# A fused audio tower on one core: the down weights in another order, one raw buffer used three times, their loads ahead of row releases

## The chip, the cores and the metric

The kernel runs on one core of a Trainium2 chip as one launch. The metric is the device time in microseconds (us) of that core, from start to end. The engines are named as in the profile: PE is TensorE (matmul), PEld its weight load, DVE is VectorE, ACT is ScalarE, POOL is GpSimd, and SP is SyncE, whose queue issues most of the transfers. "SPq" marks an instruction that issues a transfer on SP's queue.

## The reference, cut to what matters

The input is 16 sequences of 4000 samples. Each is cut into 250 tokens, embedded to 256 channels by a small network, given one single-head attention layer, then one transformer layer with 16 heads of 16 channels and rotary positions, and last a mixture of 8 experts, of which each token takes the best 2. The down weights `Wd` (8 experts x 512 x 256) belong to the experts:

```python
g = jnp.einsum('td,edf->etf', flat, Wg)
u = jnp.einsum('td,edf->etf', flat, Wu)
a = jax.nn.silu(g) * u
o = jnp.einsum('etf,efd->etd', a, Wd)
moe_out = jnp.einsum('te,etd->td', w, o).reshape(b, s, d)
```

## The kernel before

Three large stages follow one another. The first embeds the tokens of all sequences. The second runs all attention, sequence by sequence, as a software pipeline. The third is the experts: the tokens, sorted by expert into rows of a buffer in HBM (`x_rows`), are taken in 70 tiles of 128 rows through up and down projections.

**The pipeline (lines 352 to 366).** B = 16 sequences, so they are numbered 0 to 15 and LAST is 15. Each engine has a hand-written `step(m1, k0, k1, k2, k3)`, called for k from -3 to 16 with the sequences k-1 to k+3; k from 2 to 12 is a hardware loop, the rest is unrolled. A call with a sequence outside 0 to 15 does nothing, so the last steps thin out. The letters of the parts are stages of one sequence: `a_` the first attention, `b_` the projections to queries, keys and values with rotary positions, `z_` scores, maxima, exponentials and weighted values of the 16 heads, `c_` output projection, second norm, routing to experts and the scatter of the rows. The order in which an engine takes these parts is the order written in its `step`, and every hand-over between engines is a semaphore.

**The z stage.** PE makes the scores of 12 units (`z_scores`, lines L708 and L712), DVE takes their maxima (`z_maxima`, L1487), and the maxima are transposed and copied to `mxT` (`z_copy_max`, L1504). [...] Then PE makes the scores again with the maxima taken off (`z_shift`, L734 and L737), ACT takes the exponentials (`z_exps`, L1057), and PE weighs the values (L750). Two banks serve each of the two rounds of scores, so PE is never more than two units ahead of DVE or ACT.

**The down weights.** Each of the 8 experts' 512 x 256 down weights is split into a high and a low half-precision part. `load_down(n)` on SP (L458) brings the n-th of them (512 KB) into a raw buffer, `d_first_part` on ACT (L1094) makes the high part WDH, and `d_second_part` on DVE (L1516) the low part WDL. `DOWN` says which expert is the n-th. All this happens while sequence 15 is in the pipeline, in places of the `step`s, and in buffers that the pipeline no longer needs: `DRAW` names four of them (two on the attention's normed input `xn` and what follows it, one on the rotary buffer `t12`, one on the query stacks `qst`). WDL lies over buffers of the pipeline too, which is why DVE's second parts wait for `b_qkv` and `b_vz`. PE waits for all 8 only in the experts (`d_split`).

**SP's order around it.** In its loop SP does for each sequence c: `shift_rows(c + 1)`, `keep_h2(c)` (a store of the residual rows to HBM, L429), `free_h2(c)`. The last waits until the four scatters of sequence c's rows by POOL (`c_scatter`, L1831) have landed, and then tells DVE that the buffer `h2` may be written again (`c_residual`, L1557). SP is one queue: what stands behind a wait is not issued before it ends. The lines that say this order are

```python
load_down(0)
load_down(1)
shift_rows(LAST - 1)
keep_h2(LAST - 2)
load_down(2)
```

and they come after the loop's `free_h2(12)`.

## Time and profile before

| | |
|---|---|
| median of 3 runs | 1039.54 us (1039.18 to 1039.93) |
| profiled execution | 1038.92 us, its span 1037.1 us |
| mean granted TensorE clock | 0.936 of full |
| PE busy | 910.5 us (88%) |
| DVE, ACT, POOL busy | 696.1 (67%), 524.9 (51%), 329.2 us (32%) |
| the chain that ended last | PE 76%, DVE 8%, DMA 6%, ACT 4% |
| PE busy from 420 to 520 us | 96.1 of 100 us |
| PE busy from 580 to 660 us | 50.8 of 80 us |

The span is the time between the first and the last instruction of the profiled execution; the device time holds 1.8 us around it. Busy shares are sums over a stage or the whole. The chain that ended last follows the last instruction back through what released it; only what stands on it sets the time. The last two rows of the table are from the busy time of each engine in stretches: the middle of the pipeline, and its last steps, in which the down weights are prepared.

### The profile page before, as it was taken

How to read it: one execution, taken by the hardware profiler on the slowest of the kernel's cores; microseconds unless marked ns; L12 is line 12 of the kernel's file. 1: busy time of each engine (PE TensorE's matmuls, PEld its weight loads, DVE VectorE, ACT ScalarE, POOL GpSimd, SP SyncE). 2: the span in 40 equal slices, each digit the busy share in tenths (PEclk: the TensorE clock that was granted, in tenths of full speed). 3: DMA queues.
4: the chain of work that ended last, by engine and by line, in shares of the span. 5: the costliest groups of instructions: out<-in, count | busy, mean ns of one | idle time of the engine just before them, and what ended most of it. 6: DMA issues, size and time to landing. Idle time of an engine off the chain costs nothing.

```text
span 1037.1 us, 22529 instructions
## 1 busy us (share of the span) xinstructions
PE 910.5 (88%) x6394; PEld 594.6 (57%) x6395; DVE 696.1 (67%) x1918; ACT 524.9 (51%) x1150; POOL 329.2 (32%) x519
## 2 busy tenths in 40 slices
PE   7999945899999999999899767199999999999950
PEld 2787834566666666666566433156666666666630
DVE  6789644789999999999898745444444454454425
ACT  3877522566666677677666545133333333333320
POOL 1000001234444444444344423223334334334330
PEclk7999976899999999999999878689999999999985
DMA  6322100001101110011111222323343333333439
GB/s 159 108 82 82 42 1 0 1 12 34 27 26 31 31 31 25 27 28 28 29 31 32 73 82 85 95 45 56 59 62 53 61 60 55 61 62 52 63 56 292
DMA packets 67926, 58.03 MB, mean 56 GB/s; under 512 B 25245, under 2 KB 59583, under 8 KB 67888
## 3 DMA queue, kind: packets, MB, share of 16 engines
q1 hardware_dynamic: 42440, 32.98, 12.1%
q0 software_dynamic: 18416, 17.96, 10.4%
q10 hardware_dynamic: 7032, 6.61, 2.0%
q8 instruction: 21, 0.34, 0.1%
q14 instruction: 17, 0.14, 0.0%
HBM read 29.76 MB, written 27.18 MB: 55 GB/s over the span
## 4 chain that ended last, share of the span: by engine, by line
PE 76%; DVE 8%; DMA 6%; ACT 4%; issue 3%; SPq 1%; POOL 1%; POOLq 0%; DVEq 0%; ACTq 0%
PE bank L876 17%; PE bank L891 9%; PE bank L564 6%; PE bank L604 4%; PE bank L712 4%; PE bank L750 3%; PE bank L737 3%; PE bank L734 3%; PE bank L677 3%; PE bank L883 3%; PE bank L708 3%; PE bank L630 2%; PE bank L775 2%; PE bank L759 2%; PE bank L793 2%
## 5 line engine op out<-in xcount | busy, mean ns | idle before, releaser
L876 PE MATMUL bank<-WH,pool 128*128 x560 | 190.9, 382 | 1.1 <-DVE pool L1702 1.1
L1715 DVE TENSOR_TENSOR pool<-bank,pool 128x256 f16<-128x256 f32 x140 | 52.9, 419 | 165.8 <-ACT pool L1148 163.4
L1487 DVE TENSOR_REDUCE pool<-bank 125x4 f32<-125x500 f32 x192 | 125.0, 673 | 12.4 <-PE bank L712 6.4
L1877 POOL DMA_INDIRECT h_rows<-pool x70 | 108.8, 1554 | 24.6 <-issue 24.6
L1057 ACT ACTIVATE pool<-bank 125x500 f32<-125x500 f32 x192 | 107.0, 614 | 10.4 <-PE bank L737 10.1
L876 PE MATMUL bank<-WL,pool 128*128 x280 | 106.9, 382 | 0.0
L891 PE MATMUL bank<-pool 128*128 x840 | 105.3, 274 | 1.8 <-DVE pool L1715 1.4
L1158 ACT ACTIVATE pool<-bank,pool 128x256 f32<-128x256 f32 x70 | 33.1, 473 | 124.8 <-PE bank L891 124.8
L891 PEld LDWEIGHTS bank<-pool 128*128 128x128 f16 x840 | 75.8, 97 | 35.5 <-issue 25.5
L1748 POOL TENSOR_TENSOR gate_p<-mhalf 1x1 f32<-1x1 f32 x134 | 26.4, 197 | 217.4 <-DMA h_rows<-pool 113.9
L1753 POOL TENSOR_TENSOR pool<-pool,mhalf 125x2 f32<-125x2 f32 x32 | 27.7, 865 | 209.8 <-DVE pool L1370 209.8
L564 PE MATMUL bank<-pool 128*128 128x256 f16 x768 | 90.5, 275 | 0.9 <-DVE pool L1312 0.9
L1148 ACT ACTIVATE pool<-bank 128x256 f16<-128x256 f32 x140 | 46.1, 381 | 78.1 <-PE bank L883 78.1
L876 PEld LDWEIGHTS bank<-WH,pool 128*128 128x128 f16 x560 | 55.1, 98 | 53.0 <-issue 3.4
L1831 POOL DMA_INDIRECT x_rows<-pool x64 | 78.1, 1221 | 20.1 <-issue 20.1
L564 PEld LDWEIGHTS bank<-pool 128*128 128x128 f16 x768 | 75.1, 99 | 14.6 <-DVE pool L1312 1.5
L712 PE MATMUL bank<-pool 128*128 128x250 f16 x384 | 74.6, 276 | 3.5 <-ACT pool L1048 2.0
L737 PE MATMUL bank<-pool 128*128 128x500 f16 x192 | 73.6, 397 | 0.4 <-ACT pool L1057 0.2
L994 ACT ACTIVATE pool<-bank,bqk 128x250 f16<-128x250 f32 x64 | 26.5, 465 | 67.8 <-PE bank L604 67.8
L712 PEld LDWEIGHTS bank<-pool 128*128 128x128 f16 x384 | 36.8, 100 | 39.8 <-ACT pool L1048 14.5
L734 PE MATMUL bank<-maskkb,identb 125*128 125x500 bf16 x128 | 50.4, 394 | 9.6 <-DMA pool<-pool 8.1
L708 PE MATMUL bank<-maskqb,identb 125*128 125x500 bf16 x128 | 49.8, 389 | 7.3 <-DVE pool L1487 7.2
(262 smaller groups left out, 2003.1 us busy)
## 6 DMA issues: line engine op xcount, KB each, us to landing
pool<-x_rows SPq DMA_DIRECT2D x70, 128.0 KB, 2.3
pool<-in_L_ffn_Wg SPq DMA_DIRECT2D x16, 256.0 KB, 2.7
pool<-in_L_ffn_Wu SPq DMA_DIRECT2D x16, 256.0 KB, 3.0
pool<-in_L_ffn_Wd SPq DMA_DIRECT2D x8, 512.0 KB, 4.7
h_rows<-pool SPq DMA_DIRECT2D x16, 250.0 KB
pool<-h_rows SPq DMA_DIRECT2D x8, 448.0 KB
out<-pool ACTq DMA_DIRECT2D x8, 448.0 KB
pool<-x_rows SPq DMA_DIRECT2D x70, 6.0 KB, 1.6
```

Of the source, the lines that this page charges most:

```text
L564: mm(o, hp[par][:, at:at + FULL], wp[:, m, :], start=(m == 0 and n == 0), stop=False)
L708: mm(flat(o), identb[0:T, :], maskqb[0:T, :].unsqueeze(1).to_broadcast([T, REP, T]), start=True, stop=False, skip_group_check=True)
L712: last = mm(o[:, j], QTs[:, (2 * two + j) * QT + t], KTs[:, g * QT + k:(g + 2) * QT:QT, 0:T], start=(t != k), stop=True, skip_group_check= ...
L734: mm(o, identb[0:T, :], maskkb[0:T, :].unsqueeze(1).to_broadcast([T, REP, T]), start=True, stop=False)
L737: mm(o, KTs[:, ORDER.index(g) * QT + k], QTs[:, pair * QT + t:(pair + REP) * QT:QT, 0:T], start=(t != k), stop=True).then_inc(s["b_st_ps"], 1)
L876: last = mm(bank((G, U)[which], (F,)), xp[:, c], flat(wp[:, ds(e, 1), c, F * which:F * (which + 1)]), start=(c == 0 and n == 0), stop=(c = ...
L891: last = mm(bank(Y, (D,)), ap[:, c], flat(wp[:, ds(e, 1), c, :]), start=(c == 0 and n == 0), stop=(c == FC - 1 and n == 2))
L1057: A(PT[n // NKV % 2][0:T, n % NKV], bank(RING[n % 2], (REP * T,), parts=T), ACT.Exp, scale=float(HD) ** -0.5).then_inc(s["b_exp"], 1)
L1487: V.tensor_reduce(heads_, bank(RING[n % 2], (2, 2, T), parts=T), AX.X, ALU.max).then_inc(s["b_s_max"], 1)
L1715: last = V.tensor_tensor(gaTl[:, half], bank((3, 5)[n], (2, 128)), gaTh[:, half], ALU.subtract)
L1831: P.indirect_dma_start(out=x_rows, out_offset=bass.IndirectOffsetOnAxis(ap=dnow[0:T, k, t:t + 1], axis=0), in_=h2[0:T, t], in_offset=None) ...
L1877: P.indirect_dma_start(out=h2_rows, out_offset=bass.IndirectOffsetOnAxis(ap=meta[k].bitcast(i32)[:, NE:NE + 1], axis=0), in_=yo[par], in_o ...
```

## The change

The expert order becomes 4, 5, 2, 3, 6, 7, 0, 1. The raw buffers are taken in the order 0, 1, 2, 0, 2, 0, 3, 2, so the first serves the loads 0, 3 and 5, and the query stacks only load 6. On SP the loop is one turn shorter; its last turn stands written out, with `free_h2(12)` behind the loads 0 and 1, and the loads 2 to 5 stand ahead of `free_h2(13)`. The waits of the loads change with their buffers. ACT takes its first parts at other places of its `step`, and DVE its second parts.

```diff
-        DRAW = (pool[:, WDW // 2:WDW // 2 + FC * D], pool[:, WDW // 2 + FC * D:WDW // 2 + 2 * FC * D],
-                t12.rearrange("p t n -> p (t n)")[:, 0:FC * D], qst.bitcast(f32).rearrange("p h d -> p (h d)")[:, 0:FC * D])
-        draw = lambda n: DRAW[n if n < 4 else 2 + n % 2]
+        raw_d = (pool[:, WDW // 2:WDW // 2 + FC * D], pool[:, WDW // 2 + FC * D:WDW // 2 + 2 * FC * D],
+                 t12.rearrange("p t n -> p (t n)")[:, 0:FC * D], qst.bitcast(f32).rearrange("p h d -> p (h d)")[:, 0:FC * D])
+        draw = lambda n: raw_d[(0, 1, 2, 0, 2, 0, 3, 2)[n]]
...
-        DOWN = [4, 5, 6, 7, 0, 1, 2, 3]
+        DOWN = [4, 5, 2, 3, 6, 7, 0, 1]
...
-            with sp.Fori(0, B - 3) as c:
+            with sp.Fori(0, LAST - 3) as c:
...
                 if n == 2:
                     sp.wait_ge(s["b_stacks"], B)
-                    sp.wait_ge(s["b_vz"], B)
-                if n == 3:
+                if n >= 2:
+                    sp.wait_ge(s["d_high"], n - 1)
+                if n in (3, 4, 5, 7):
+                    sp.wait_ge(s["d_split"], {3: 1, 4: 3, 5: 4, 7: 5}[n])
+                if n == 6:
                     sp.wait_ge(s["b_T_ps"], B * STACKS)
-                if n >= 4:
-                    sp.wait_ge(s["d_split"], n - 1)
...
+            shift_rows(LAST - 2)
+            keep_h2(LAST - 3)
             load_down(0)
             load_down(1)
+            free_h2(LAST - 3)
             shift_rows(LAST - 1)
             keep_h2(LAST - 2)
             load_down(2)
-            free_h2(LAST - 2)
             load_down(3)
             load_down(4)
+            load_down(5)
+            free_h2(LAST - 2)
+            load_down(6)
             shift_rows(LAST)
             keep_h2(LAST - 1)
-            load_down(5)
-            load_down(6)
             load_down(7)
             free_h2(LAST - 1)
             keep_h2(LAST)
```

In ACT's `step`:

```diff
             def step(m1, k0, k1, k2, k3):
+                d_first_part(k1, 4)
                 z_copy_stack(k1, 2)
                 b_scale_qkv(k2, 0)
+                d_first_part(k1, 5)
                 c_copy_cx(k0)
-                d_first_part(k0, 7)
-                d_first_part(k1, 3)
+                d_first_part(k1, 6)
                 b_scale_qkv(k2, 1)
                 d_first_part(k2, 0, 1)
...
-                d_first_part(k1, 4)
...
                 z_exps(k1, 2, 3)
+                d_first_part(k2, 2)
                 a_exps(k3)
                 z_exps(k1, 4, 5)
-                d_first_part(k1, 5)
+                d_first_part(k1, 7)
                 c_route_exp(k0)
+                d_first_part(k2, 3)
                 z_exps(k1, 6, 7)
...
-                d_first_part(k1, 6)
                 z_copy_stack(k2, 0)
                 z_copy_stack(k2, 1)
-                d_first_part(k2, 2)
                 z_copy_context(k1, 1)
```

In DVE's second part and `step`:

```diff
-                    if n == 2:
+                    if n == 4:
                         dve.wait_ge(s["b_vz"], B)
+                    if n == 6:
+                        dve.wait_ge(s["d_split"], 6)
...
                 c_residual(m1)
-                d_second_part(k0, 3, 4)
+                d_second_part(k0, 4, 5)
...
                 d_second_part(k1, 0, 1)
+                d_second_part(k0, 6)
                 c_logits(m1)
...
                 c_place(m1)
-                d_second_part(k0, 5)
+                d_second_part(k0, 7)
                 a_residual(k2)
                 b_stats(k2)
+                d_second_part(k1, 2, 3)
                 c_normed_input(k0)
-                d_second_part(k1, 2)
-                d_second_part(k0, 6)
...
-                d_second_part(k0, 7)
```

How this moves the instructions is shown at three places. The lines of the changed kernel are one to six higher than before.

SP's queue, from the end of its loop on. L439 is `shift_rows`, L429 `keep_h2`, L458 (now L459) `load_down`; the waits for `b_scat` are `free_h2`. Before:

```order
L442 REGISTER_ALU [waits b_scat]
L442 COMPARE_AND_BRANCH
L458 DMA pool<-in_L_ffn_Wd 128x4x256 [waits a_h1]
L458 DMA pool<-in_L_ffn_Wd 128x4x256
L439 DMA pool<-pool 2x8x256 [waits b_mxT]
L439 DMA pool<-pool 2x8x256
L429 DMA h_rows<-pool 250x1x256 [waits b_h2]
L458 DMA pool<-in_L_ffn_Wd 128x4x256 [waits b_vz,b_stacks]
L458 DMA pool<-in_L_ffn_Wd 128x4x256 [waits b_scat,b_T_ps]
L458 DMA pool<-in_L_ffn_Wd 128x4x256 [waits d_split]
L439 DMA pool<-pool 2x8x256 [waits b_mxT]
```

The same stretch in the changed kernel, behind `shift_rows(13)`:

```order
L429 DMA h_rows<-pool 250x1x256 [waits b_h2]
L459 DMA pool<-in_L_ffn_Wd 128x4x256 [waits a_h1]
L459 DMA pool<-in_L_ffn_Wd 128x4x256
L439 DMA pool<-pool 2x8x256 [waits b_scat,b_mxT]
L439 DMA pool<-pool 2x8x256
L429 DMA h_rows<-pool 250x1x256 [waits b_h2]
L459 DMA pool<-in_L_ffn_Wd 128x4x256 [waits d_high,b_stacks]
L459 DMA pool<-in_L_ffn_Wd 128x4x256 [waits d_split,d_high] x3
L459 DMA pool<-in_L_ffn_Wd 128x4x256 [waits b_scat,b_T_ps,d_high]
L439 DMA pool<-pool 2x8x256 [waits b_mxT]
```

The first two loads now stand ahead of a wait for `b_scat`, load 2 no longer waits for `b_vz`, and five loads instead of three lie between `keep_h2(13)` and the last `shift_rows(15)`.

ACT, while the exponentials of sequence 14 are taken and up to those of sequence 15. L1094 (now L1098) is a first part, L1057 (L1061) exponentials, L1048 (L1052) a copy of a transposed stack, L1063 (L1067) a copy of the context. Before:

```order
L1057 ACTIVATE pool<-bank 125x500 x4
L1087 ACTIVATE pool<-pool 125x8 x2
L1057 ACTIVATE pool<-bank 125x500 x4
L1063 ACTIVATE pool<-bank 128x4x125
L1057 ACTIVATE pool<-bank 125x500 x2
L1048 ACTIVATE pool<-bank 128x8x125 x2
L1094 ACTIVATE pool<-pool 128x1024
L1063 ACTIVATE pool<-bank 128x4x125
L1048 ACTIVATE pool<-bank 128x8x125
```

and now:

```order
L1061 ACTIVATE pool<-bank 125x500 x2
L1098 ACTIVATE pool<-pool 128x1024
L1061 ACTIVATE pool<-bank 125x500 x2
L1091 ACTIVATE pool<-pool 125x8 x2
L1098 ACTIVATE pool<-pool 128x1024
L1061 ACTIVATE pool<-bank 125x500 x4
L1067 ACTIVATE pool<-bank 128x4x125
L1061 ACTIVATE pool<-bank 125x500 x2
L1052 ACTIVATE pool<-bank 128x8x125 x2
L1067 ACTIVATE pool<-bank 128x4x125
L1098 ACTIVATE pool<-pool 128x1024
L1052 ACTIVATE pool<-bank 128x8x125
```

First part 2 has moved from behind the two stack copies to between the exponentials, first part 3 has joined it there, and first part 4 now stands ahead of the third stack copy of sequence 15.

DVE, from the end of `c_place(13)` (L1603, now L1609) to the first maxima of sequence 15 (L1487, now L1491). L1541 (L1547) is `c_normed_input(14)`, L1516 (L1522) a second part. Before:

```order
L1601 TENSOR_REDUCE pool<-pool 125x4 [waits c_dve]
L1603 CAST pool<-pool 125x4 [waits c_dve]
L1541 TENSOR_SCALAR pool<-H,pool 125x256 [waits c_stat]
L1541 TENSOR_SCALAR pool<-H,pool 125x256
L1516 SCALAR_TENSOR_TENSOR pool<-pool 128x1024 [waits d_high,b_vz]
L1487 TENSOR_REDUCE pool<-bank 125x2x2 [waits b_s_ps] x4
```

and now:

```order
L1607 TENSOR_REDUCE pool<-pool 125x4 [waits c_dve]
L1609 CAST pool<-pool 125x4 [waits c_dve]
L1522 SCALAR_TENSOR_TENSOR pool<-pool 128x1024 [waits d_high] x2
L1547 TENSOR_SCALAR pool<-H,pool 125x256 [waits c_stat]
L1547 TENSOR_SCALAR pool<-H,pool 125x256
L1491 TENSOR_REDUCE pool<-bank 125x2x2 [waits b_s_ps] x4
```

Two second parts stand there instead of one, ahead of the normed input, and without the wait for `b_vz`.

## Rows read from the trace of the kernel before

**Rows 1.** Chain that ended last, 582 to 613 us: start, duration, what.
```profile
582.60 3.83 DMA x_rows<-pool
586.82 0.41 SPq L458
...
608.22 0.24 POOL pool L1769
608.53 3.89 DMA pool<-in_L_ffn_Wd
```
**Rows 2.** Timeline of SP: start, time, line, transfer; `shift_rows` of sequences 14 and 15.
```profile
587.82 1.15 SPq L439 DMA_DIRECT2D pool<-pool  x2
...
627.70 1.10 SPq L439 DMA_DIRECT2D pool<-pool  x2
```
**Rows 3.** Timeline of PE; in brackets idle time before the row and its releaser.
```profile
592.10 0.60 PE L734 MATMUL bank<-maskkb,identb 125*128 125x500 bf16 x1 [4.86 <-DMA pool<-pool]
...
595.36 0.60 PE L734 MATMUL bank<-maskkb,identb 125*128 125x500 bf16 x1 [0.59 <-ACT pool L1057]
...
607.78 0.39 PE L712 MATMUL bank<-pool 128*128 128x250 f16 x2
...
615.48 0.60 PE L708 MATMUL bank<-maskqb,identb 125*128 125x500 bf16 x1 [6.87 <-DVE pool L1487]
...
630.07 0.60 PE L734 MATMUL bank<-maskkb,identb 125*128 125x500 bf16 x1 [2.84 <-DMA pool<-pool]
...
632.54 0.62 PE L734 MATMUL bank<-maskkb,identb 125*128 125x500 bf16 x1
```
**Rows 4.** Timeline of ACT, first part 0, two pairs of exponentials, the third stack copy.
```profile
591.64 1.06 ACT L1094 ACTIVATE pool<-pool 128x1024 f16<-128x1024 f32 x1 [8.52 <-DMA pool<-in_L_ffn_Wd]
...
599.16 1.07 ACT L1057 ACTIVATE pool<-bank 125x500 f32<-125x500 f32 x2 [1.33 <-PE bank L737]
...
601.73 1.25 ACT L1057 ACTIVATE pool<-bank 125x500 f32<-125x500 f32 x2 [1.13 <-PE bank L737]
...
617.37 1.01 ACT L1048 ACTIVATE pool<-bank 128x1000 f16<-128x1000 f16 x1 [3.39 <-PE bank L692]
```
**Rows 5.** Timeline of DVE.
```profile
571.45 0.69 DVE L1429 TENSOR_TENSOR H<-H,bank 125x512 f32<-125x512 f32 x1 [0.22 <-PE bank L658]
...
590.47 0.19 DVE L1479 COPY pool<-pool 125x128 f16<-125x128 f16 x1
...
603.44 0.73 DVE L1541 TENSOR_SCALAR pool<-H,pool 125x256 f32<-125x256 f32 x2
...
614.75 1.26 DVE L1487 TENSOR_REDUCE pool<-bank 125x4 f32<-125x500 f32 x2
616.53 0.68 DVE L1487 TENSOR_REDUCE pool<-bank 125x4 f32<-125x500 f32 x1 [0.52 <-PE bank L712]
618.21 0.68 DVE L1487 TENSOR_REDUCE pool<-bank 125x4 f32<-125x500 f32 x1 [0.99 <-PE bank L712]
```
**Rows 6.** Lines L458 (the eight loads, issue to landing) and L1516 (the second parts, ns).
```profile
DMA to landing us min/median/max: 3.4/4.7/6.9
...
L1516 DVE SCALAR_TENSOR_TENSOR pool<-pool x8: 1206/1224/1226, 592.8 to 649.2; 128x1024 f16<-128x1024 f32 x8
```
**Rows 7.** Stretches: busy time of PE, PEld, DVE, ACT, POOL, granted clock, DMA share, GB/s.
```profile
592.00:601.00 9.00, 8.32 (x30) 3.87 (x30) 4.52 (x13) 6.58 (x15) 1.89 (x7) 0.50 0.07 25
...
618.00:624.00 6.00, 5.03 (x30) 3.02 (x30) 5.46 (x11) 1.91 (x3) 0.00 (x0) 0.97 0.54 178
630.00:638.00 8.00, 7.93 (x30) 4.06 (x30) 3.01 (x10) 4.58 (x8) 1.50 (x5) 0.50 0.54 163
```
**Rows 8.** Timeline of POOL: behind `c_place(13)`, last scatter of 13, behind `c_place(14)`.
```profile
603.68 0.21 POOL L1748 TENSOR_TENSOR gate_p<-mhalf 1x1 f32<-1x1 f32 x1 [6.73 <-DVE pool L1603]
...
610.38 1.18 POOL L1831 DMA_INDIRECT x_rows<-pool  x1 [0.30 <-issue]
...
640.79 1.03 POOL L1748 TENSOR_TENSOR gate_p<-mhalf 1x1 f32<-1x1 f32 x1 [9.21 <-DVE pool L1603]
```

## The prediction

> **What bounds the kernel now.** I read the page first: PE is busy 88% of the span and makes 76% of the chain that ended last, so time is won only where PE stands still. The busy time by stretches then says where: between 420 and 520 us PE is busy 96 of 100 us, between 580 and 660 us only 51 of 80. That is where the down weights are prepared.
>
> The chain of waits names two stops there. At 582.60 POOL issues the last scatter of sequence 12; only when it has landed does SP get past `free_h2(12)` and issue load 0, at 586.82. The second begins at 608.22 with the copy of the values on POOL (`b_vz`), for which load 2 waited: issued 608.53, there 3.89 us later [rows 1]. ACT, DVE and PE stand in order behind those loads. On ACT first part 0 follows 8.52 us of idle time, so ACT was free at 583.12 [rows 4]. On DVE the maxima of sequence 15 start at 614.75 [rows 5], though PE had made the first pair of scores by 608.17 (607.78 + 0.39), and PE waits 6.87 us for them [rows 3]. In these rows the reader should see that neither stop is lack of an engine: both are places in SP's queue.
>
> **Part 1: loads 0 and 1 ahead of `free_h2(12)`.** They now wait only for the attention of sequence 15, whose residual ends at 572.14 (571.45 + 0.69) [rows 5]; even with the longest landing of 6.9 us [rows 6] both are there by about 580, before ACT is free at 583.12. The first parts 0 and 1 run inside ACT's former idle time. Two things follow.
> - The transfers of `shift_rows(14)` are issued at 587.82 as before (they wait for the maxima, not for the loads), but no megabyte of weights is ahead of them. From issue to PE's first `z_shift` it was 4.28 us (587.82 to 592.10); for sequence 15, whose last load had landed, 2.37 us (627.70 to 630.07) [rows 2, 3]. Gain 1.91.
> - ACT came late to the first exponentials, behind parts 0 and 1. PE's third `z_shift` unit stands 3.26 us behind the first (592.10 to 595.36, with 0.59 idle for ACT), at sequence 15 2.47 us (630.07 to 632.54) [rows 3]. Gain 0.79.
>
> Together 2.70 us. The earlier loads cross POOL's scatters of sequence 12, and nobody but SP waits for those.
>
> **Part 2: load 2 without `b_vz`, parts 2 and 3 early.** Load 2 now needs the stacks of sequence 15, done at 590.66 (590.47 + 0.19) [rows 5], and load 3 the second part 0, one 1.22 us instruction later [rows 6]. With the median landing of 4.7 us they arrive at about 595.4 and 596.7. ACT takes part 2 behind the fourth exponential and part 3 behind the sixth. Each lasts 1.06 us, and there ACT idles 1.33 and 1.13 us for PE [rows 4]; they cost nothing, and up to 2.1 us if that idle time went. DVE takes the second parts 2 and 3 behind `c_place(13)`, which POOL sees finished at 603.68 [rows 8], now about 601.0; 2 x 1.22 and the normed input of 0.73 us [rows 5] end at 604.2. PE's first scores of sequence 15 come at 608.17 - 2.70 = 605.47, so DVE is free for them. The maxima start at 605.47 instead of 614.75: 9.28 us earlier, of which 2.70 is counted. Gain 6.58.
>
> **Part 3: what the stop left behind.** After it PE ran at half clock (L708 takes 0.60 us), and DVE, which bounds these scores, waited for it 0.52 and 0.99 us between maxima [rows 5]. Without the stop PE comes from full speed. Gain 1.51; between 0, if PE is throttled all the same, and 2.0.
>
> **Part 4: the parts 4 to 7.** Load 4 waits for the second part 2, which ends near 602.2, so it is there at 606.9. ACT takes part 4 ahead of the third stack copy of sequence 15, which it reaches at about 605.8: it waits 1.1 us, works 1.06 and copies 1.01 [rows 4], so the stack is ready at 609.0. PE needs it for the seventh unit. DVE takes 0.63 us for a maximum (1.26 for two) [rows 5] and is two units behind PE, with the division of the first context between them (an estimate of 0.6 us, as one maximum): 605.5 + 5 x 0.63 + 0.6 = 609.2. Covered by 0.2 us. Part 6 needs load 6, which stands behind `free_h2(13)`: last scatter at 610.38 - 2.70, landed 3.8 later at 611.5 as the one at 582.60 was [rows 1, 8], load there at 616.2. ACT has nothing to do then until `h2` of sequence 14 near 617. On DVE the second parts 4, 5 and 6 (3.7 us) stand ahead of the logits of sequence 14, for which DVE waited before for PE. Cost 0. In the last step two first and two second parts vanish; DVE and ACT wait there for PE's output projection, so I take 0, between 0 and one second part, 1.2.
>
> **Part 5: the clock.** After each wait for the shift PE ran at 0.50 for some 9 us (592 to 601, and 630 to 638); after the stop at 615.48 it was back at 0.97 from 618 on [rows 7]. The restarts will now fall elsewhere. At sequence 15 PE was busy 7.93 of 8 us and ACT 4.58: at full clock all of it would be worth up to 3.4 us, a return after 3 us instead of 8 about 2.2. At sequence 14 ACT was busy 6.58 of 9 us, so at most 2 can come there. One return in three was early: I take half of 2.2, 1.1, between 0 (both as before, the nearest rows in kind) and 5.4.
>
> **The sum.** 2.70 + 6.58 + 1.51 + 1.1 = 11.9 us. The profiled execution took 1038.92, so 1027.0; the median of the runs lies 0.6 above it: **1027.6 us**, 1.15% less.
>
> **The rivals.**
> *A: load 6 comes late and is in the way of `shift_rows(15)`.* Behind `c_place(14)`, where a second part followed at once, POOL's first instruction took 1.03 us; behind `c_place(13)`, with no second part, 0.21 [rows 8]. The change puts two second parts there. If POOL waits for both, the scatters of 13 move by up to 2.2 us, load 6 is issued at 613.7 and lands between 618.4 and 620.6, while `shift_rows(15)` goes out at about 616.9. That is the state of sequence 14 before, and costs its 1.91: 1029.5. Against it: a gap between the two second parts would let POOL in after the first, and the values copy on POOL waits for PE's weighted values until 605 in any case. The Trainium skill, SBUF — State Buffer, section "Who interferes with whom", says that a DVE instruction with two SBUF inputs contends with a GpSimd instruction that reads SBUF, and a second part has two such inputs; by that rule this rival's first step always happens.
> *B: the loads are slow.* With 6.9 us each [rows 6], load 2 comes at 597.6 and pushes the next pair of exponentials by about 2 us, and load 4 comes at 609.1, so that the stack is ready at 611.2 instead of 609.2. Cost 1.5 (PE's two banks keep some of it off) + 2.0 = 3.5: 1031.1. For it: loads 2 and 3, and 4 and 5, go out 1.2 us apart and share the engines, as loads 0 and 1 did. Against it: those two had the shift and a store among them.
> *C: the clock comes back early both times.* About 3 us more: 1024.6.
> *D: the change doesn't do what it says at the second stop.* Load 2 now waits for `d_high` as well, loads 3 to 5 for `d_split`, and a chain of such waits across SP, ACT and DVE could hold a load as long as `b_vz` did. Then only the first stop goes, gain 2.7: 1036.8. Against it: by the times above only load 4 is waited for, and that 1.1 us.
> *E: slower.* Part 4 stands at the head of ACT's step, and behind it are the stack copy, the scores, all that follows. Each us that load 4 lands after 607.1 is a us of the kernel. Issued at 602.2, it eats the whole gain when it lands after 619.0, 16.8 us later, and a landing after 20 us gives about 1042. The longest of eight was 6.9.
>
> **How the numbers follow.** The forecast gets 0.60, A 0.20, B 0.10, C 0.05, D 0.03, E 0.02. The range goes from 1024.2, just beyond C, to 1030.8: it takes in A, and the clock term at nothing together with part of B; all of D and E and half of B lie outside, about 0.1, and some 0.03 below. A measurement of this kernel can tell some 0.2%, 2.1 us. All cases but E are faster by more: faster 0.97, same 0.01, slower 0.02.
>
> **What would show it.** Right: loads 0 and 1 issued near 572; no idle time before first part 0; PE's first `z_shift` of sequence 14 near 590.2; load 2 issued near 590.8; the maxima of sequence 15 start near 605.5, and PE has no wait over 1 us between 593 and 614; the shift of sequence 15 goes out near 616.9. Wrong: ACT idle for a load ahead of parts 2, 3 or 4 by more than 1 us (B); load 6 landing after `shift_rows(15)` is issued, and that shift taking 4 us to PE instead of 2.4 (A); PE's clock at 0.50 for less than 5 us after either shift (C); the kernel's gain before 608 us under 2 us, or the stop at 608 still there (D). If the time after 660 us, the experts, changed by more than 0.5 us, the picture would be wrong as a whole, since nothing there is touched.

## The result and the profile after

| | before | changed |
|---|---|---|
| median of 4 runs each | 1039.74 us (1039.18 to 1040.78) | 1031.24 us (1030.04 to 1032.17) |
| profiled execution, its span | 1038.92, 1037.1 | 1030.31, 1028.5 |
| mean granted TensorE clock | 0.936 | 0.942 |
| PE busy | 910.5 (88%) | 907.7 (88%) |
| DVE, ACT, POOL busy | 696.1, 524.9, 329.2 | 695.9, 525.1, 334.0 |
| PE busy, 580 to 660 us | 50.8 of 80 | 48.82 of 80 |

The changed kernel takes 0.9917 of the time of before, 95% interval [0.9899, 0.9934]. That is 8.5 us less where 11.9 were forecast, and 0.4 us above the upper end of the range. The direction was right, the range missed.

`shift_rows(z)` is the pair of 8 KB transfers on SP that brings the maxima of sequence z from `mxT` into the query stacks; PE's `z_shift` of z waits for it. The steps can be followed in SP's queue of the changed kernel (start, time in which the issues of the group lie, engine, line, what moves, count):

```profile
573.34 0.96 SPq L459 DMA_DIRECT2D pool<-in_L_ffn_Wd  x2
588.89 1.14 SPq L439 DMA_DIRECT2D pool<-pool  x2
590.07 0.87 SPq L429 DMA_DIRECT2D h_rows<-pool  x1
591.87 22.25 SPq L459 DMA_DIRECT2D pool<-in_L_ffn_Wd  x5
...
619.03 1.11 SPq L439 DMA_DIRECT2D pool<-pool  x2
621.17 0.46 SPq L459 DMA_DIRECT2D pool<-in_L_ffn_Wd  x1
...
655.33 1.51 SPq L487 DMA_DIRECT2D x_rows<-pool  x1
```

Loads 0 and 1 now go out at 573.34, 15.5 us before `shift_rows(14)`. Load 2 goes out at 591.87, 3.0 us behind that shift, where it was 608.53 before, 20.7 us behind it [rows 1, 2]. From one shift to the next it is 30.14 us (588.89 to 619.03) and was 39.88 (587.82 to 627.70). Of these two executions all of the gain lies there, and it is larger than what the medians show; where the rest may have gone is told below. The last row, at 655.33, is the last store of zero rows behind the pipeline, which the table of the experiments uses.

ACT in the same view (in brackets the idle time ahead and what ended it):

```profile
584.17 2.00 ACT L1098 ACTIVATE pool<-pool 128x1024 f16<-128x1024 f32 x2
...
597.65 1.06 ACT L1098 ACTIVATE pool<-pool 128x1024 f16<-128x1024 f32 x1 [1.40 <-DMA pool<-in_L_ffn_Wd]
598.62 1.05 ACT L1061 ACTIVATE pool<-bank 125x500 f32<-125x500 f32 x2
599.93 1.05 ACT L1098 ACTIVATE pool<-pool 128x1024 f16<-128x1024 f32 x1
600.88 1.06 ACT L1061 ACTIVATE pool<-bank 125x500 f32<-125x500 f32 x2
...
607.48 1.05 ACT L1098 ACTIVATE pool<-pool 128x1024 f16<-128x1024 f32 x1
609.11 1.01 ACT L1052 ACTIVATE pool<-bank 128x1000 f16<-128x1000 f16 x1 [0.58 <-PE bank L696]
...
618.57 1.06 ACT L1098 ACTIVATE pool<-pool 128x1024 f16<-128x1024 f32 x1 [4.60 <-DMA pool<-in_L_ffn_Wd]
```

The 8.52 us of idle time ahead of first part 0 [rows 4] are gone. In their place part 2 waits 1.40 us for its load (597.65), and parts 2 and 3 stand between the exponentials. Part 4 (607.48) waits for nothing, and the stack copy behind it waits for PE, not for a load. Part 6 (618.57) ends an idle time in which ACT had no other work; its load had landed 0.46 us before the shift was issued.

PE in the same stretch:

```profile
591.28 0.60 PE L738 MATMUL bank<-maskkb,identb 125*128 125x500 bf16 x1 [2.88 <-DMA pool<-pool]
593.76 0.63 PE L738 MATMUL bank<-maskkb,identb 125*128 125x500 bf16 x1
599.24 0.39 PE L741 MATMUL bank<-pool 128*128 128x500 f16 x1 [1.21 <-ACT pool L1061]
601.52 0.39 PE L738 MATMUL bank<-maskkb,identb 125*128 125x500 bf16 x1 [0.98 <-ACT pool L1061]
...
606.86 0.39 PE L716 MATMUL bank<-pool 128*128 128x250 f16 x2
...
621.42 0.60 PE L738 MATMUL bank<-maskkb,identb 125*128 125x500 bf16 x1 [2.86 <-DMA pool<-pool]
```

The first `z_shift` of sequence 14 comes 2.39 us behind its shift's issue (591.28 - 588.89), not 4.28. The two waits for L1061 are what PE pays for the two parts on ACT and for ACT's wait for load 2: it stands 1.21 and 0.98 us for exponentials.

DVE and POOL:

```profile
601.85 2.35 DVE L1522 SCALAR_TENSOR_TENSOR pool<-pool 128x1024 f16<-128x1024 f32 x2
607.29 2.06 DVE L1491 TENSOR_REDUCE pool<-bank 125x4 f32<-125x500 f32 x3 [2.43 <-PE bank L716]
619.26 3.63 DVE L1522 SCALAR_TENSOR_TENSOR pool<-pool 128x1024 f16<-128x1024 f32 x3
...
602.09 1.03 POOL L1753 TENSOR_TENSOR gate_p<-mhalf 1x1 f32<-1x1 f32 x1 [7.69 <-DVE pool L1609]
603.32 2.01 POOL L1836 DMA_INDIRECT x_rows<-pool  x1 [0.20 <-issue]
605.64 1.20 POOL L1836 DMA_INDIRECT x_rows<-pool  x1 [0.31 <-issue]
```

The maxima of sequence 15 start at 607.29, directly behind PE's first scores; the stop at 608 is gone. Beside the second parts 2 and 3 POOL's 1x1 instruction takes 1.03 us and the issue of its first scatter 2.01, where they took 0.21 [rows 8] and 1.26 in the kernel before; the next scatter takes 1.20 in both.

And the busy time by stretches (columns as in [rows 7]: PE, PEld, DVE, ACT, POOL busy, the granted clock, the DMA share, GB/s):

```profile
592.00:596.00 4.00, 4.00 (x15) 2.50 (x14) 2.10 (x2) 2.68 (x5) 2.40 (x4) 0.51 0.79 223
596.00:600.00 4.00, 2.79 (x26) 1.35 (x26) 2.04 (x10) 2.60 (x7) 0.00 (x0) 1.00 0.29 99
...
622.00:629.00 7.00, 7.00 (x30) 3.79 (x27) 2.44 (x8) 4.22 (x8) 2.06 (x5) 0.50 0.37 108
```

At sequence 14 the clock was back at full from 596 on, 7 us behind the shift's issue and not 13 as before [rows 7], and in those 4 us PE is busy only 2.79. At sequence 15 PE is at half clock for all of 622 to 629, and busy all of it.

### The profile page after: what moved, and what is told of

Read it like the earlier page. It is cut to its first block, busy times and chain, and to the rows that moved or that the text cites. A ratio compares the mean times of both kernels' runs of the same rounds, so it can differ in the third digit from the quotient of the medians.

```text
span 1028.5 us, 22528 instructions
## 1 busy us (share of the span) xinstructions
PE 907.7 (88%) x6394; PEld 592.9 (58%) x6395; DVE 695.9 (68%) x1918; ACT 525.1 (51%) x1150; POOL 334.0 (32%) x519
## 3 DMA queue, kind: packets, MB, share of 16 engines
HBM read 29.76 MB, written 27.18 MB: 55 GB/s over the span
## 4 chain that ended last, share of the span: by engine, by line
PE 74%; DVE 9%; DMA 7%; ACT 4%; issue 4%; SPq 1%; POOL 1%; POOLq 0%; DVEq 0%; ACTq 0%
PE bank L880 16%; PE bank L895 8%; PE bank L568 6%; PE bank L608 4%; PE bank L716 4%; PE bank L754 3%; PE bank L681 3%; PE bank L738 3%; PE bank L712 3%; PE bank L741 3%; PE bank L887 3%; DMA h_rows<-pool 3%; PE bank L779 3%; PE bank L634 2%; PE bank L763 2%
## 5 line engine op out<-in xcount | busy, mean ns | idle before, releaser
L1491 DVE TENSOR_REDUCE pool<-bank 125x4 f32<-125x500 f32 x192 | 125.1, 673 | 13.8 <-PE bank L716 7.7
L1061 ACT ACTIVATE pool<-bank 125x500 f32<-125x500 f32 x192 | 107.0, 614 | 11.3 <-PE bank L741 11.1
L895 PEld LDWEIGHTS bank<-pool 128*128 128x128 f16 x840 | 75.7, 97 | 37.1 <-issue 27.3
L738 PE MATMUL bank<-maskkb,identb 125*128 125x500 bf16 x128 | 50.4, 394 | 8.2 <-DMA pool<-pool 6.1
L1316 DVE TENSOR_TENSOR pool<-pool 128x500 f16<-128x500 f32 x64 | 42.2, 675 | 19.0 <-ACT pool L962 18.7
```

The source lines that it names most:

```text
L738: mm(o, identb[0:T, :], maskkb[0:T, :].unsqueeze(1).to_broadcast([T, REP, T]), start=True, stop=False)
L895: last = mm(bank(Y, (D,)), ap[:, c], flat(wp[:, ds(e, 1), c, :]), start=(c == 0 and n == 0), stop=(c == FC - 1 and n == 2))
L1061: A(PT[n // NKV % 2][0:T, n % NKV], bank(RING[n % 2], (REP * T,), parts=T), ACT.Exp, scale=float(HD) ** -0.5).then_inc(s["b_exp"], 1)
L1491: V.tensor_reduce(heads_, bank(RING[n % 2], (2, 2, T), parts=T), AX.X, ALU.max).then_inc(s["b_s_max"], 1)
```

## The experiments

Stretches between fixed points of SP's queue compare single executions better than the whole does. "Start" is the first `shift_rows`, "14" the time from `shift_rows(14)` to `shift_rows(15)`, "15" from there to the last store of the zero rows behind the pipeline, "experts" all behind it, "stretch" from the first `shift_rows` to the last store of those zero rows. Nothing but the two columns in the middle is touched by any kernel here, except by the one that fills ahead of the experts. The runs were made in four sets, each with the kernel before in it; the changed kernel ran again in the first (beside both parts alone and "fill"), the third (beside the filled experts and "part 2 alone, store behind") and the fourth (beside the last kernel), not in the second.

| one execution of | start | 14 | 15 | experts | stretch |
|---|---|---|---|---|---|
| before | 197.96 | 39.88 | 36.35 | 373.05 | 466.09 |
| before, 2nd to 4th | 198.50, 197.82, 199.61 | 41.45, 41.26, 39.52 | 37.23, 36.45, 37.20 | 373.80, 370.91, 371.79 | 468.60, 467.57, 466.60 |
| changed | 199.17 | 30.14 | 36.30 | 373.17 | 456.16 |
| changed, 2nd to 4th | 199.65, 198.52, 200.56 | 31.76, 30.15, 30.13 | 36.77, 36.28, 36.44 | 373.35, 373.98, 372.27 | 458.30, 456.20, 456.27 |
| part 1 alone | 199.82 | 35.77 | 37.17 | 373.67 | 462.71 |
| part 2 alone | 199.94 | 31.79 | 36.78 | 372.91 | 458.35 |
| part 2 alone, store behind | 200.07 | 31.84 | 36.79 | 373.86 | 458.37 |
| store behind | 200.62 | 28.65 | 36.77 | 372.39 | 455.19 |
| parts later | 198.61 | 28.91 | 37.23 | 372.97 | 455.92 |
| fill | 198.14 | 30.59 | 37.38 | 373.77 | 457.79 |
| fill and later | 197.98 | 27.18 | 33.82 | 372.95 | 450.77 |
| fill, later, fill ahead of the experts | 198.22 | 27.18 | 33.84 | 372.57 | 450.81 |
| fill, later, store behind | 198.25 | 27.00 | 32.47 | 373.43 | 449.12 |

### Part 1 alone, and part 2 alone

Part 1 alone, on the kernel before:

```diff
-            with sp.Fori(0, B - 3) as c:
+            with sp.Fori(0, LAST - 3) as c:
...
+            shift_rows(LAST - 2)
+            keep_h2(LAST - 3)
             load_down(0)
             load_down(1)
+            free_h2(LAST - 3)
             shift_rows(LAST - 1)
```

> The kernel before, with only loads 0 and 1 moved ahead of free_h2(12). Sum theory (the two stops add up): the third z_shift unit of sequence 14 comes 2.7 to 2.8 us earlier than before, measured from the last transposes before the shift; load 2 still waits for b_vz, and since that wait ends by PE's weighted values, the second stop moves along whole. Time 2.7 us under the kernel before, 1037.0, and up to 1 us less where the clock comes back early after the shift as it did in the changed kernel. Rival (the first stop is slack for the second: what is won at the shift is lost again at the stop for load 2): the same time as before, 1039.7.

Part 2 alone, on the changed kernel:

```diff
+            free_h2(LAST - 3)
             load_down(0)
             load_down(1)
-            free_h2(LAST - 3)
             shift_rows(LAST - 1)
```

> The changed kernel with loads 0 and 1 put back behind free_h2(12), so all of the change but its first part. Sum theory: the first stop is back (first z_shift of sequence 14 4.2 us behind its transfer's issue, ACT idle some 8 us ahead of first part 0), the second is gone; gain 11.9 - 2.7 by my forecast, by the changed kernel's own trace (9.8 us won until the shift of sequence 15, 2.1 of it before the scores of sequence 15) 7.7 us: 1032.0. Load 2 now has 4 us more until ACT wants it, so ACT does not idle for it. Rival (load 2's lateness in the changed kernel eats the first part's gain): this kernel is within 1 us of the changed one, 1030.5 to 1031.5.

Measured: part 1 alone 1037.95 us against 1039.9, ratio 0.9979 [0.9967, 0.9991], 2.0 us less. Part 2 alone 1032.16, ratio 0.993 [0.9911, 0.995], 7.7 less. The changed kernel took 1033.17 in the same set, so by these medians part 1 added nothing to part 2. In the stretch of one execution each, against the mean of the four of before (467.2), part 1 alone gains 4.5, part 2 alone 8.9, and both together (mean of the four of the changed kernel, 456.7) 10.5. So in single executions the two parts overlap by 2.9 us, with a spread among like executions of 2.5 (before) and 2.1 us (changed). ACT with part 1 alone:

```profile
609.78 1.06 ACT L1097 ACTIVATE pool<-pool 128x1024 f16<-128x1024 f32 x1 [5.31 <-DMA pool<-in_L_ffn_Wd]
```

The second stop stays whole, with 5.31 us of ACT idle for load 2. And ACT with part 2 alone:

```profile
592.16 1.06 ACT L1098 ACTIVATE pool<-pool 128x1024 f16<-128x1024 f32 x1 [7.04 <-DMA pool<-in_L_ffn_Wd]
...
598.98 1.05 ACT L1098 ACTIVATE pool<-pool 128x1024 f16<-128x1024 f32 x1
```

Here the first stop stands (7.04 us), and part 2 at 598.98 does not wait: ACT comes later to it, and load 2, issued 2.4 us behind the store, landed 4.4 us after its issue, at 597.7. What part 1 gains at the front is partly waited for again at part 2. That is not all of the 2.9: with part 1 alone PE's half clock behind the shift lasted only 3.5 us (from 3.25 to 6.75 us behind its issue, read in stretches of a quarter of a us, as all such times below), and in the four executions of before 10.25 to 13.75, so some of its 4.5 us is an early return of the clock, and how much was not tested.

### Store behind loads 2 and 3

```diff
             shift_rows(LAST - 1)
-            keep_h2(LAST - 2)
             load_down(2)
             load_down(3)
+            keep_h2(LAST - 2)
             load_down(4)
```

> The changed kernel with keep_h2(13), a store of 250 KB, behind the loads 2 and 3 instead of ahead of them. Queue theory: load 2 takes 5.7 to 6.5 us to land because the store is ahead of it on SP's queue; here it takes 4.7, ACT's idle time ahead of first part 2 (1.40 and 2.17 us in two profiles) falls below 0.9, and the stretch from shift_rows(14) to shift_rows(15) is 29 to 30.5 us. Rival (it is load 3 right behind load 2 that shares the engines with it): idle time and stretch as in the changed kernel, 30.1 to 31.8.

Measured: 1029.82, ratio 0.9891 [0.9875, 0.9908]; 14 takes 28.65 us, 1.5 less than the fastest of the changed kernel. SP and ACT:

```profile
590.39 1.14 SPq L439 DMA_DIRECT2D pool<-pool  x2
593.37 1.55 SPq L459 DMA_DIRECT2D pool<-in_L_ffn_Wd  x2
...
597.65 1.05 ACT L1098 ACTIVATE pool<-pool 128x1024 f16<-128x1024 f32 x1
```

Load 2 is issued 2.98 us behind the shift, as in the changed kernel, and part 2 runs 4.28 us later without idle time: the load landed after 4.1. With the store of 250 KB issued 1.8 us ahead of it on the queue it landed after 5.76. So the store made 1.7 us of difference. All eight profiled executions with the store at that distance (the changed kernel four times, parts later, and three of those with fillers) have 5.8, and those with the store behind 3.4, 4.1 and 4.3. The stretch shows the gain plainly (28.65 against 30.14, 31.76, 30.15 and 30.13); the intervals of the two ratios overlap, and the changed kernel did not run in this set.

The same edit on part 2 alone, where load 2 was not waited for, should then bring nothing:

> The changed kernel without its first part (loads 0 and 1 behind free_h2(12)), and with the store keep_h2(13) behind loads 2 and 3. Landing theory: without the first part ACT comes 2.7 us later to first part 2 and never waited for load 2, so the store's place gives nothing here: stretch 31 to 32 us as with the store ahead (31.79), time 1032. Beside the 28.65 us with the first part and the store behind, the first part is then worth its 2.7 us, and in the changed kernel load 2's landing took it. Rival (the store's place is worth 1.5 to 2.5 us by itself, whatever ACT waits for): 29.5 to 30.3, time 1030.

Measured: 1032.49, ratio 0.9926 [0.991, 0.9942], 14 takes 31.84 us against 31.79. So the store costs through part 2's wait and through nothing else that shows. It also gives the worth of part 1: in stretch 14 1.7 us with the store ahead (31.79 and 30.14), 3.2 with the store behind (31.84 and 28.65). In each of these pairs PE's half clock ends 13.5 us behind the shift without part 1 and 7.0 with it.

### First parts 2 and 3 later

```diff
-                d_first_part(k2, 2)
                 a_exps(k3)
                 z_exps(k1, 4, 5)
...
-                d_first_part(k2, 3)
                 z_exps(k1, 6, 7)
+                d_first_part(k2, 2)
                 a_copy_probs(k3)
                 z_exps(k1, 8, 9)
+                d_first_part(k2, 3)
```

> The changed kernel with ACT's first part 2 two exponentials later, behind those of the units 6 and 7, and part 3 behind those of 8 and 9. Landing theory (what the changed kernel lacks against my forecast is ACT's wait for load 2, which PE and the exponentials pay): no idle time for a load ahead of part 2, the stretch from shift_rows(14) to shift_rows(15) 28.3 to 30 us, 1.4 to 2 less than in the changed kernel's profiles, and the time 1030. Rival (ACT's own work, two parts of 1.05 us among the exponentials, is what delays): the idle time goes, but the stretch stays 30 to 31.5, since the parts are only moved. Second rival: second part 3 on DVE then ends later than PE's first scores of sequence 15, and the maxima start up to 1 us late.

Measured: 1029.56, ratio 0.9897 [0.9878, 0.9917]; 14 takes 28.91. ACT:

```profile
597.75 1.25 ACT L1061 ACTIVATE pool<-bank 125x500 f32<-125x500 f32 x2
598.90 1.05 ACT L1098 ACTIVATE pool<-pool 128x1024 f16<-128x1024 f32 x1
```

Two exponentials run before part 2, and nothing waits for the load. Store behind (1.5) and parts later (1.2) remove the same wait by two ways and give about the same in that stretch.

### The clock: filling matmuls

Twelve 128x512 matmuls of a constant, into a bank whose users are done, stand ahead of PE's wait for the shift at sequences 14 and 15. They add work whose result nobody reads.

```diff
+            def stay_warm(z, which, n):
+                if isinstance(z, int) and z in which:
+                    pe.wait_ge(s["b_qkv"], B * QT)
+                    for _ in range(n):
+                        mm(bank(YB[0], (4, 128)), onesb[:], onesb[:].unsqueeze(1).to_broadcast([128, 4, 128]), start=True, stop=True)
...
                 a_scores(k2)
+                stay_warm(k0, (LAST - 1, LAST), 12)
                 z_shift(k0, 0, 1)
```

> The changed kernel with 12 filler matmuls of 512 columns (0.213 us each at full clock, 2.6 us) on PE into a bank that nobody reads any more, ahead of the wait for shift_rows(14) and for shift_rows(15), where PE stood still 2.9 us. Clock theory: PE is at 1.0 when the shifts land and stays there; at sequence 15 the 8.4 us at half clock until 629.9 shrink, worth 2 to 3.4 us; at sequence 14 ACT waits for load 2 anyway, worth 0 to 0.5. Time 1028.5. Rival (the stretch is bounded by ACT and by the two banks, not by PE's clock): under 1 us less, 1030.5. If the fillers delay the shifts, the same or up to 1 us more.

Measured: 1032.85, ratio 0.9935 [0.9911, 0.9959]: no gain over the changed kernel, which took 1033.17 in the same set and 1031.24 at first. Its ACT:

```profile
596.76 1.06 ACT L1105 ACTIVATE pool<-pool 128x1024 f16<-128x1024 f32 x1 [3.26 <-DMA pool<-in_L_ffn_Wd]
...
627.22 1.06 ACT L1105 ACTIVATE pool<-pool 128x1024 f16<-128x1024 f32 x1 [1.67 <-DMA pool<-in_L_ffn_Wd]
```

And its PE:

```profile
618.01 2.76 PE L816 MATMUL bank<-onesb 128*128 128x512 bf16 x12
620.93 0.39 PE L738 MATMUL bank<-maskkb,identb 125*128 125x500 bf16 x1 [0.16 <-DMA pool<-pool]
629.18 0.60 PE L738 MATMUL bank<-maskkb,identb 125*128 125x500 bf16 x1 [2.32 <-ACT pool L1068]
...
638.76 3.40 PE L779 MATMUL bank<-Wo,pool 128*125 128x256 f32 x8 [0.68 <-ACT pool L1079]
```

The fillers do what they should: behind the shift L738 takes 0.39 us instead of 0.60. But the faster PE and ACT run into the loads, 3.26 us for load 2 and 1.67 for load 7. PE stands 2.32 us at 629.18 and is at half clock again afterwards (0.60; the output projection at 638.76 takes 3.40 us for 8). So a full clock at the shift does not help as long as the loads are waited for. To test that, the fillers with the waits for both loads taken away:

```diff
                 z_exps(k1, 11)
+                d_first_part(k1, 7)
...
                 c_divide_context(k0, 1)
+                d_second_part(k0, 7)
```

(the first part 7 and the second part 7 leave their earlier places, and parts 2 and 3 stand as in "parts later").

> Fillers as in the earlier run ahead of both shifts, first parts 2 and 3 two exponentials later, first part 7 behind all exponentials of sequence 15, second part 7 behind the divisions of its context. With fillers alone ACT idled 3.26 us for load 2 and 1.67 us for load 7 and PE fell back to half clock behind the second. If these two waits were all that took the clock's gain: no idle time for a load among the exponentials, stretch from shift_rows(14) to shift_rows(15) 27 to 28.5 us (30.59 with fillers alone), from there to the last fill of x_rows 34.5 to 35.5 (37.38), time 1026. Rival (the exponentials bound both stretches at either clock): 29.5 and 36.3, time 1030.

Measured: 1023.93, ratio 0.9849 [0.9829, 0.987]; 14 takes 27.18 and 15 takes 33.82. Windows:

```profile
592.00:600.00 8.00, 7.01 (x60) 3.28 (x59) 6.20 (x23) 7.39 (x15) 3.04 (x5) 1.00 0.46 148
615.00:622.00 7.00, 6.83 (x41) 3.09 (x40) 4.98 (x10) 4.54 (x12) 3.63 (x7) 1.00 0.38 99
```

Full clock in both. Alone the fillers give nothing, and parts later gains 1.7 (1031.24 to 1029.56); both, with part 7 moved, gain 7.3. In stretch 14 all four corners were measured: 30.14 in the changed kernel, 30.59 with fillers, 28.91 with parts later, 27.18 with both. There the two limits hide one another: alone -0.4 and 1.2, together 3.0. In stretch 15 (36.30, now 33.82) a corner is missing. First and second part 7 were moved together with the fillers and never without them, so how much of these 2.5 us is the clock and how much is the work of part 7, out of the way of exponentials and maxima, is not shown.

The same 60 times ahead of the first expert tile, on the kernel of the last run:

```diff
+            stay_warm(0, (0,), 60)
```

> The kernel with fillers and later parts (1023.9), and 60 filler matmuls more between PE's last matmul of the pipeline and its wait for the first expert tile, where PE stands still 16 us. Without them the first tiles ran at half clock, from 664.4 to about 671 in the changed kernel, some 6.5 us of which full clock gives half back. Clock theory: 2.5 to 3.3 us less, 1021. Rival (the first tiles wait for DVE and ACT between matmuls, so PE's clock matters less): under 1 us, 1023.3. If the fillers outlast the loading of the first tile, it is slower by what they overrun, up to 2 us.

Measured: 1024.72, ratio 0.9851 [0.9832, 0.987], no gain. Its PE behind the fillers:

```profile
658.15 0.41 PE L875 MATMUL bank<-C,pool 128*128 128x128 f32 x2 [1.18 <-DMA pool<-x_rows]
...
659.63 0.56 PE L887 MATMUL bank<-WH,pool 128*128 x1 [1.07 <-DVE pool L1715]
```

They ended at 656.97. The clock was full until 659, then PE had idled 1.18 and 1.07 us more, and from 660 to 663 it stood at 0.50; without them it did until 662. Whether fillers that reach further would help is open.

The best of the pieces together, fillers, parts later and the store behind:

> The kernel with fillers and later parts (1023.9), with the store keep_h2(13) behind loads 2 and 3 as well. There load 2 was waited for no more, so by the landing theory the store's place is worth nothing now: stretch from shift_rows(14) to shift_rows(15) 27.2 us within 0.4, time 1023.9 within the noise. Rival (an earlier second part 2 and 3 on DVE helps the maxima): up to 1 us less.

Measured: **1022.61** (1021.27 to 1023.67) against 1039.7, ratio 0.9846 [0.982, 0.9871]. It is the lowest median of the study, 8.6 us below the changed one, but its interval overlaps that of the kernel without the store's move. Its SP:

```profile
587.90 1.13 SPq L439 DMA_DIRECT2D pool<-pool  x2
590.88 1.55 SPq L459 DMA_DIRECT2D pool<-in_L_ffn_Wd  x2
592.48 0.87 SPq L429 DMA_DIRECT2D h_rows<-pool  x1
...
614.90 1.12 SPq L439 DMA_DIRECT2D pool<-pool  x2
```

Stretch 14 is 27.00 us (27.18 without the store's move), as long as a sequence of the full pipeline (27.2 to 27.3 from shift 13 to shift 14). Whether a sequence 14 with less work beside it could take less was not tested. The rest of the difference is in stretch 15, 32.47 against 33.82, and it is one group, PE's output projection of sequence 15. Without and with the store's move:

```profile
631.65 3.32 PE L779 MATMUL bank<-Wo,pool 128*125 128x256 f32 x8 [0.68 <-ACT pool L1079]
...
631.62 1.99 PE L779 MATMUL bank<-Wo,pool 128*125 128x256 f32 x8 [0.68 <-ACT pool L1079]
```

From `shift_rows(15)` to there both executions agree within 0.03 us; then the clock fell to half in the first and not in the second. Nothing here shows that the store did that, so these 1.3 us are no worth of its place.

### Where the gain of the stretch went

The stretch between the first shift and the end of the pipeline gained 10.5 us in the mean of four, the medians only 8.5. Both kernels were therefore run again, unchanged.

> The kernel before, one more profile, for what varies between executions of one kernel. If the throttle's moments move between executions, the stretch from shift_rows(14) to shift_rows(15), 39.88 us in the first profile, differs by up to 2 us here as it did in the changed kernel (30.14 and 31.76); if the changed kernel alone varies, it is within 0.3 us of 39.88. First shift_rows is between 197.9 and 200 us.

> The changed kernel once more. If the 1.2 us by which its pipeline started later than that of the kernel before (first shift_rows at 199.17 instead of 197.96 us) belongs to the execution and not to the change, this profile can start anywhere between 197.9 and 200, the difference of first shift_rows and end stays 9.9 to 10.1 us smaller than before up to the experts, and the medians differ by 8.5 to 10. If it belongs to the change, the start is 199.2 again.

> The kernel before, a third profile. From first shift_rows to the last fill of x_rows it took 466.09 and 468.60 us; the changed kernel 456.16, 458.30 and 456.20. If the missing 1 to 2 us between that gain (10.4 by the means) and the 8.4 of the medians are the chance of a few profiles, this stretch is below 467 here, or the start (first shift_rows, 197.96 and 198.50 us before; 199.17, 199.65, 198.52 after) is above 199.

> The changed kernel a third time, beside the next two. ACT idles 1.4 to 2.5 us for load 2 ahead of first part 2, and the stretch from shift_rows(14) to shift_rows(15) is 30 to 32 us. If it is under 29.5, the 28.65 with the store behind and the 28.91 with the parts later were chance.

> A fourth profile of the kernel before, to the same question: start above 199 us or stretch below 467 us if the difference is chance; 198.0 to 198.6 and 467 to 469 if the change moves the start of the pipeline.

> A fourth profile of the changed kernel, to the same question: start anywhere from 198 to 200 us, stretch 456 to 458.3.

Measured: before 1042.67, 1038.14 and 1039.78; changed 1033.17 (ratio 0.9931 [0.9912, 0.995]), 1030.78 (0.9912 [0.9893, 0.9931]) and 1030.95. The table shows what differs outside the stretch: the start by 1.0 us in the mean (198.5 and 199.5), the experts by 0.8 (372.4 and 373.2). In both parts the two kernels are the same. The starts of all the kernels lie between 197.8 and 200.6 without order, the experts between 370.9 and 374.0. Both differences are within that; chance is the nearest explanation, but four executions of each do not settle it. Load 2's wait is there each time, with this row in the second execution of the changed kernel:

```profile
598.19 1.06 ACT L1098 ACTIVATE pool<-pool 128x1024 f16<-128x1024 f32 x1 [2.17 <-DMA pool<-in_L_ffn_Wd]
```

In that execution 14 took 31.76 us, and 30.13 to 30.15 in the three with 1.39 or 1.40 of idle time. The 0.8 us of longer idle time are only part of the 1.6. PE paid again behind it:

```profile
599.78 0.60 PE L741 MATMUL bank<-pool 128*128 128x500 f16 x1 [1.78 <-ACT pool L1061]
...
599.50:606.00 6.50, 6.22 (x31) 3.40 (x31) 4.57 (x14) 5.11 (x11) 2.65 (x2) 0.50 0.10 23
```

The clock had returned early there, was full from 596 to 599 (0.98), fell in PE's wait of 1.78 us for the late exponentials and stayed at half until 606. So a load that lands late can cost more than the wait for it.

## Why the prediction was wrong where it was

**Part 1, right.** The first `z_shift` was to come 1.91 us sooner behind its shift and came 1.89 sooner (2.39 for 4.28); the third unit was to gain 2.70 and gained 2.67 (7.54 behind the issue before, 4.87 now).

**Part 2, right in the size of the stop, wrong in what the first parts cost: the step that failed.** The maxima started 26.93 us behind the shift's issue and now start 18.40 behind it. Of the gain of 8.53, 1.99 had been reached at PE's first scores (19.96 and 17.97), so the stop gave 6.54, forecast 6.58. The step that failed is "With the median landing of 4.7 us they arrive at about 595.4 and 596.7", with "they cost nothing" behind it. Load 2 took 5.76 us, because the store stood 1.8 us ahead of it on the queue, which I had named only for loads 0 and 1. The kernel before could have told it: its one load directly behind a store, issued at 629.78, landed after 6.8 us, and load 2, with no store near, after 3.9. So ACT idled 1.39 to 2.17 us. Without that wait (store behind) stretch 14 gains 11.2 us for the 9.7 of the changed kernel, at the same return of the clock: 1.5 of the missing 2.2 are this step. Also the idle time of ACT in which parts 2 and 3 were to lie, 1.33 and 1.13 us [rows 4], belonged to a PE at half clock; when the clock came back early, it was gone, and the parts stood in PE's way for 1.21 and 0.98 us.

**Part 3, a little small.** Between the maxima's start and the next shift 1.21 us were gained, 1.51 forecast.

**Part 4, right.** Load 4 was not waited for, the copy behind part 4 waited for PE, and part 6 met next to no work (the next instruction on ACT could have started at 619.34 and did at 619.53). Stretch 15 is unchanged (36.3 for 36.35), and so is the last step.

**Part 5, the term that was mis-sized.** 1.1 us were forecast for an earlier return of the clock. It did come earlier at sequence 14, from 596 on, and gave nothing: between the third `z_shift` unit and the first scores 0.7 us were lost (the gain fell from 2.67 to 1.99). With the wait for load 2 gone (store behind) the same way gained 0.8 instead (the first scores 16.47 us behind the shift's issue), so there it was the wait that took it. At sequence 15 the clock stayed at 0.50 until after 629, as in the profiled execution of before, and two of the other three of the changed kernel were alike. In the second one it was back 5.75 us behind that shift's issue and not 11, and stretch 15 was 36.77 us and not 36.30: the clock fell again from 12.5 to 16 us. With the store behind it was back after 5.75 us too, and PE reached its output projection 19.2 us behind the shift instead of 20.5. Then it fell there, and the projection took 3.61 us instead of 1.99, so stretch 15 was 36.77 once more. An early return at 15 was worth nothing, because each time a second fall took it back.

Together: 9.7 us in stretch 14 of the profiled executions, for 11.9. By the terms of the sum, of the missing 2.2 1.1 is the clock, 0.7 the way from the third unit to the first scores, and 0.3 the stop's remainder. By the run with the store behind, which undoes the cause, 1.5 is the wait for load 2; the two counts cut the same 2.2 us, since the wait took what the clock gave. What is missing beyond that in the medians, 1.2 us, has the size of the differences outside the stretch, which the change does not touch; that these are chance is not shown.

**Rival A, half true.** Its first step came: POOL was held beside the second parts (1.03 us and 2.01 us in the rows above). By the Trainium skill, SBUF — State Buffer, section "Who interferes with whom", a DVE instruction with two SBUF inputs holds up a GpSimd one that reads SBUF; the trace agrees for the 1x1 instruction. That page infers of `tensor_tensor`, which has two such inputs as well, that it leaves the generation of descriptors alone. Here the issue of a scatter was held: 2.01 or 2.02 us instead of 1.26 in all eight profiled executions in which it starts at that place inside second part 3. The row indices of a scatter lie in SBUF, so this may be the reading of them, and the trace cannot tell it from the descriptors. The rival's last step did not come: load 6 had landed before part 6 at 618.57, the shift was issued at 619.03 and took 2.39 us to PE. That was close, by 0.46 us. The rival's time, 1029.5, lies nearer to the result than the forecast, but its mechanism cost nothing.

**Rival B, the nearest.** Its first half is what happened: load 2 came late and pushed the exponentials, at a price of 1.2 to 1.5 us by the two runs that removed it, which is the 1.5 I had worked out. Its reason was another one, the store ahead and not two loads side by side: with the store behind, loads 2 and 3 go out together and land in time. Its second half, load 4, did not come. Its sign, ACT idle for a load by more than 1 us, did. I had given it 0.10, and the range let only part of it in on top of a clock term of nothing; both happened.

**C** was true at one of two places in the profiled execution, and worth nothing there. In the second execution of the changed kernel it was true at both (half clock until 6.75 and 5.75 us behind the shifts), and that is the slowest of the four by its stretch, 458.30 us, since each time the clock fell again. **D and E** did not come.

## What to carry to other kernels

Idle time on an engine is a cover only at the clock under which it was measured: before work is put there "at no cost", ask what remains of it if the feeding engine goes at full speed. Look at what stands ahead of a critical load on its own queue, not at its median landing; moving one store behind it was worth as much as moving the work. And where two limits lie over one another, here a load's landing and the clock, test them together: in stretch 14 the fillers alone lost 0.4 us, the later parts alone gained 1.2, and both gained 3.0. Then change nothing else in the same run, or the share of each is lost, as here in stretch 15.

## What the runs showed of the hardware

- A load of 512 KB issued 1.8 us behind a store of 250 KB on the same queue landed after 5.8 us in eight executions of five kernels; with the store behind it, after 3.4, 4.1 and 4.3 us; 2.4 us behind the store (part 2 alone), after 4.4. Two 8 KB transfers reached PE 4.28 us after their issue behind two such loads, and 2.39 us with none ahead.
- With PE's wait for a shift (2.8 to 5.0 us) the clock went to half in every execution without fillers, and for how long differed between like executions. Behind `shift_rows(14)` of the kernel before it was back 13.5 us after the shift's issue in two executions and 16.75 in two, with stretches of 39.88 and 39.52, and of 41.45 and 41.26 us. Behind `shift_rows(15)` of the changed kernel it was back after 11.0, 11.0, 11.25 and 5.75 us, PE having idled 2.85 to 2.87 us each time; where it came back early it fell once more. From 622 to 629 it stood at 0.50 with PE busy all the time (7.00 of 7).
- The clock also fell in a wait of 1.78 us of PE for late exponentials (second execution of the changed kernel), and did not in the wait of 1.21 us at the same place in the first.
- An indirect transfer whose issue on POOL starts while a second part runs on DVE is held for nearly the rest of it: 2.01 or 2.02 us instead of 1.26 with 0.9 us of the part left, 2.18 instead of 1.20 with 1.1 left (third execution of before), 1.59 and 1.54 instead of 1.26 and 1.20 with 0.5 left (fill and later). Where the part starts after the issue, even 0.1 to 0.4 us after it, the issue takes its usual 1.2 to 1.3 us.
- The start of the pipeline, which no kernel touches, lay between 197.8 and 200.6 us after the span's start. A difference of one or two us between single executions of this kernel says nothing before it is found in its stretch.
